# Variances of 16 tiles at a time in place of 8, with 40 places for X and 64 for G, in a graph-attention layer with layer norm

## The chip, the cores and the metric

The kernel runs on one core of one Trainium2 chip. The metric is the device time of one execution in microseconds (us). The core has five engines that run side by side and wait for each other on semaphores: TensorE (PE in the profile; its weight loads are PEld), VectorE (DVE), ScalarE (ACT), GpSimd (POOL) and SyncE (SP), and 16 DMA engines.

## What is computed

A graph has 50,000 nodes with 256 features and 25,000 edges, sorted by their destination. `dst`, `src` and `edge_attr` (128 wide) belong to the edges.

```python
h = x @ Wn.T + bn
e = edge_attr @ We.T + be
a = leaky_relu(sum((h[src] + e) * attn, axis=-1), 0.01)
a = exp(a - segment_max(a, dst)[dst])
a = a / (segment_sum(a, dst)[dst] + 1e-16)
out = relu(segment_sum(h[src] * a[:, None], dst))
y = x + out
result = (y - mean(y)) / sqrt(var(y) + 1e-5)      # over the 256 features of a node
```

## The kernel before, in words

The nodes are cut in two ways: into 313 spans of 160 nodes (index g), which take in the edges, and into 391 tiles of 128 nodes (index t), which are projected and normalized. A span has at most 128 edges. After a setup of some 95 us (edge terms, the place where each span's edges begin, the first scores) one loop over steps runs on every engine, and step t belongs to tile t. The order of the work on each engine is written out by hand as a function of t; between engines only semaphores connect it.

- POOL (`gather`, L717) fetches the x rows of a span's 128 sources into one of RG places of G with an indirect DMA. `gathered_to(t)` (L156) says how far it is by step t: 40 spans before the loop, then one a step for VAR + 4 steps, then nine in ten steps, and never more than RG ahead of the span that step t aggregates. A gather into a place waits until the aggregation that read it is done (L722).
- DVE (`scores`, L1123) multiplies a span's gathered rows with one vector to get its scores; it waits for gathers in fours (L1128). Scores are made in 12 batches (16 to 32 spans) ahead of the softmax, which runs in small pieces at fixed steps (`softmax`, L1288). From its result `weights` (L1355) makes a 128 x 160 matrix M for each span.
- PE (`aggregate`, L1020) multiplies G with M into A, ACT copies that to AT (`evacuate`, L863), ACT puts the bias in PSUM (`seed`, L872), and PE projects each tile (`project`, L1030).
- DVE takes the relu, adds x (`add_up`, L1395, at step t + 1; the result stays in X) and makes the statistics of the tile (`statistics`, L1406, at step t + 2).
- The variances are finished for VAR tiles at a time, in groups listed in VGROUPS (L165): 48 groups of 8, then one of 4 and one of 3. For a group that begins at tile t and has n tiles, DVE makes sums and apart at step t + n + 2 (L1417, L1419), square and var_n a step later (L1425, L1432), and var_e at the end of step t + n + 4 (L1438). At the same step t + n + 4 (ROOT_AT) POOL, behind the gathers of that step, waits for var_e and raises it to the power -0.5 (L752): this is rstd, called "the power" below. At step t + n + 6 DVE makes nmr from rstd (L1444), between `add_up` and `statistics`.
- ACT scales a tile in place (`apply`, L881) at step t + LAG, LAG = VAR + 7 = 15, behind the copies and seeds of that step; the first tile of each group waits for nmr (L883).
- SP (L619) stores four tiles (512 KB) as soon as their scaling is done, and after each store loads the four x tiles that take the place of the group stored before. X has RX places in XSLOTS = RX / 4 groups; the first XSLOTS groups are loaded ahead of the loop (L602 to L617).
- G is set to zero in ZERO_STEPS pieces by ACT in the setup (L818).

DVE's part of a step, in order:

```python
for g in range(made_to(t - 1), made_to(t)): weights(g)
scores(range(scored_to(t - 1), scored_to(t)))
...
add_up(t - 1)
if t in SUMS_AT: group_sums(...)
if t in SQUARE_AT: group_square(...)
if t in OFFSET_AT: group_offset(...)
statistics(t - 2)
if t in SQUARE_AT: group_variance(...)
if t - 1 in SQUARE_AT: group_base(...)
```

Of the kernel before, what the change touches and what calls it, by code (L numbers as in the profile page):

```python
# [77 lines left out]
EVEN = slice(5, 11)  # L78
AHEAD, SCORED_BEFORE = 26, 17

RG = 72
RA = 640
MR = 8
LEAD_M = 3
RX = 32
XGROUP = 4
XSLOTS = RX // XGROUP
XGROUPS = (NT + XGROUP - 1) // XGROUP
SEED_LEAD = 2
VAR = 8  # L90
STATS = 2 * VAR
JUNK = 8
ZERO_STEPS = 18
ZERO_BLOCKS = RG * KC // ZERO_STEPS


# [11 lines left out]
assert TB * TR == NM * MS  # L108
assert RG % 4 == 0 and NECH * ECH == EC and RA % SPAN == 0 and RA % P == 0


def by_pe(c):

    return 2 - c % 2


def need(t):

    return min((P * t + P - 1) // SPAN, NS - 1) if t >= 0 else -1
# [36 lines left out]
def gathered_to(t):  # L156

    if t < 0:
        return GATHERED_BEFORE
    early = min(t + 1, VAR + 4)  # L160
    return min(NS, max(need(t), 0) + RG, GATHERED_BEFORE + early + 9 * (t + 1 - early) // 10)

VGROUPS = [(t, VAR) for t in range(0, NT - VAR - 6, VAR)]  # L165
VGROUPS += [(VGROUPS[-1][0] + VAR, 4), (VGROUPS[-1][0] + VAR + 4, NT - VGROUPS[-1][0] - VAR - 4)]
SUMS_AT = [t + n + 2 for t, n in VGROUPS]
SQUARE_AT = [t + n + 3 for t, n in VGROUPS]
ROOT_AT = [t + n + 4 for t, n in VGROUPS]
OFFSET_AT = [t + n + 6 for t, n in VGROUPS]  # L170
LAG = VAR + 7
LAST_STEP = NT + LAG
# [23 lines left out]
def gnn_kernel(nc, x, src, dst, edge, Wn, bn, We, be, attn, out):  # L196
    with ExitStack() as ctx:
        def sb(name, shape, dt=F32):
            return ctx.enter_context(nc.sbuf_tensor(name, shape, dt))
# [4 lines left out]
        def sem(name):  # L204
            return ctx.enter_context(nc.semaphore(name))
# [33 lines left out]
        node0 = sb("node0", [P, TB])  # L239
        power = sb("power", [P, VAR])  # L240
        u_bc = sb("u_bc", [P, D])
# [69 lines left out]

        G = sb("G", [P, RG, D])
        M = sb("M", [P, MR, SPAN])
# [7 lines left out]
        AT = sb("AT", [P, KC, RA])  # L321
        X = sb("X", [P, RX, D])
        stats = sb("stats", [P, STATS, 6])
# [48 lines left out]
        def turned_edges(c):  # L372

            return X[:, c % 2, 0:by_pe(c) * P]
# [11 lines left out]
        def projected(j):  # L386
            return R[j % 4][:, 0:D]
# [53 lines left out]
        
        s_gather = [sem(f"s_gather{i}") for i in range(RG // 4)]
        s_score = sem("s_score")
# [230 lines left out]
        def _(pool):  # L674
# [42 lines left out]
            def gather(g):  # L717

                if g < RG and g % 4 == 0:
                    pool.wait_ge(s_gzero, g // 4 + 1)  # L720
# [91 lines left out]
        def _(act):  # L812
# [5 lines left out]
            def zero(i):  # L818
                act.activation(blocks[:, i * ZERO_BLOCKS:(i + 1) * ZERO_BLOCKS, :],  # L819
                               ones_sq[:, :].unsqueeze(1).broadcast_to([P, ZERO_BLOCKS, P]),  # L820
                               ACT.Copy, scale=0.0).then_inc(s_gzero, 1)
# [4 lines left out]
            for c in range(NECH):  # L826
# [4 lines left out]
                act.copy(turned_edges(c), turning[c % 2][:, 0:by_pe(c) * P]).then_inc(s_turned, 1)  # L831
                if c + ZERO_FIRST < ZERO_STEPS:
                    zero(c + ZERO_FIRST)
# [47 lines left out]
            def apply(t):  # L881
                if (t, VAR) in VGROUPS or t in (VGROUPS[-2][0], VGROUPS[-1][0]):
                    act.wait_ge(s_offset, [first for first, _ in VGROUPS].index(t) + 1)  # L883
                tile = X[:, t % RX, :]
                act.activation(tile, tile, ACT.Identity, bias=nmr[:, t:t + 1], scale=rstd[:, t:t + 1])\  # L885
# [217 lines left out]
        def _(dve):  # L1103
# [291 lines left out]
            def add_up(t):  # L1395

                dve.wait_ge(s_proj, t + 1)
                if t % XGROUP == 0:
                    q = t // XGROUP
                    parts = len(group_parts(x, q))  # L1400
                    dve.wait_ge(s_xin[q % XSLOTS], 16 * (q // XSLOTS + parts))
                tile = X[:, t % RX, :]
                dve.scalar_tensor_tensor(out=tile, in0=projected(t), scalar=0.0, in1=tile, op0=ALU.max,  # L1403
                                         op1=ALU.add).then_inc(s_y, 1)

            def statistics(t):  # L1406

                dve.wait_ge(s_y, t + 1)
                dve.bn_stats(stats[:, t % STATS, :], X[:, t % RX, :]).then_inc(s_stats, 1)  # L1409

# [204 lines left out]
```

## Time and profile before

| | us |
|---|---|
| median of 3 runs | 688.08 (686.82 to 690.05) |
| the profiled execution, its own time | 690.16 |
| its span, first to last instruction | 688.4 |
| busy: PE 597.7, DVE 612.2, ACT 515.8, POOL 431.7 | |

The profile comes from one execution, the profiled one. Busy times are shares of its span; an engine that waits for a semaphore is not busy. Durations of DVE instructions overlap: the next one starts before the one ahead of it has ended, so what an instruction costs is the distance to the start of the next. A line of a timeline gives start, duration, engine, line and operation, the names written and read, and in brackets the idle time ahead of it and what ended that.

### The profile page before, as it was taken

How to read it: one execution, taken by the hardware profiler on the slowest of the kernel's cores; microseconds unless marked ns; L12 is line 12 of the kernel's file. 1: busy time of each engine (PE TensorE's matmuls, PEld its weight loads, DVE VectorE, ACT ScalarE, POOL GpSimd, SP SyncE). 2: the span in 40 equal slices, each digit the busy share in tenths (PEclk: the TensorE clock that was granted, in tenths of full speed). 3: DMA queues.
4: the chain of work that ended last, by engine and by line, in shares of the span. 5: the costliest groups of instructions: out<-in, count | busy, mean ns of one | idle time of the engine just before them, and what ended most of it. 6: DMA issues, size and time to landing. Idle time of an engine off the chain costs nothing.

```text
span 688.4 us, 12491 instructions
## 1 busy us (share of the span) xinstructions
PE 597.7 (87%) x3105; PEld 523.8 (76%) x3105; DVE 612.2 (89%) x2682; ACT 515.8 (75%) x1166; POOL 431.7 (63%) x394
## 2 busy tenths in 40 slices
PE   1699258979989988989999999999998999999993
PEld 1588157869979877878778778887887878899992
DVE  1599479999999997899999899999989989999883
ACT  3552024778969876788889788888977989899997
POOL 3257577877778877568868877887887752111112
PEclk9999999999999999899999999999999999999998
DMA  9977574367867757568668677777876776665655
GB/s 257 367 244 254 111 247 155 109 209 214 255 216 233 225 186 237 157 192 264 208 205 253 211 239 231 237 237 213 250 239 196 230 219 193 191 207 187 205 180 174
DMA packets 137266, 148.63 MB, mean 216 GB/s; under 512 B 13928, under 2 KB 125695, under 8 KB 137194
## 3 DMA queue, kind: packets, MB, share of 16 engines
q1 hardware_dynamic: 117070, 119.09, 55.0%
q0 software_dynamic: 15536, 26.45, 13.8%
q10 hardware_dynamic: 4588, 2.28, 1.3%
q8 instruction: 27, 0.44, 0.3%
q14 instruction: 45, 0.37, 0.2%
HBM read 111.51 MB, written 56.41 MB: 244 GB/s over the span
## 4 chain that ended last, share of the span: by engine, by line
DVE 25%; PE 24%; POOL 24%; issue 19%; DMA 3%; ACT 2%; SPq 2%; POOLq 0%; ACTq 0%; DVEq 0%
POOL G L723 20%; PE R L1036 16%; PE A L1026 8%; DVE junk L1131 5%; DVE X L1403 4%; DVE stats L1409 4%; POOL rstd L752 3%; DVE M L1361 3%; DVE X L1118 2%; ACT X L885 1%; DVE ea_own L1118 1%; SPq L576 1%; DMA dsw<-ds_table,win_i 1%; DMA c_lin<-c_out 1%; DMA X<-in_L_gnn_Wn 1%
## 5 line engine op out<-in xcount | busy, mean ns | idle before, releaser
L1036 PE MATMUL R<-WT,AT 128*128 128x256 f32 x1564 | 413.7, 391 | 18.3 <-ACT AT L869 13.2
L723 POOL DMA_INDIRECT G<-in_x,srcidx x313 | 330.0, 1054 | 101.4 <-issue 89.0
L1036 PEld LDWEIGHTS R<-WT,AT 128*128 128x128 f32 x1564 | 277.5, 193 | 61.6 <-ACT AT L869 29.5
L878 ACT ACTIVATE R<-bn_all,has_col 128x256 f32<-128x256 f32 x391 | 186.9, 478 | 67.5 <-DVE X L1403 63.3
L885 ACT ACTIVATE X<-X,nmr,rstd 128x256 f32<-128x256 f32 x391 | 228.2, 587 | 9.8 <-DVE nmr L1444 9.7
L1026 PE MATMUL A<-M,G 128*128 128x160 f32 x1252 | 226.2, 304 | 0.7 <-DVE M L1361 0.7
L1026 PEld LDWEIGHTS A<-M,G 128*128 128x128 f32 x1252 | 208.5, 194 | 17.7 <-DVE M L1361 0.8
L1403 DVE SCALAR_TENSOR_TENSOR X<-R,X 128x256 f32<-128x256 f32 x391 | 160.0, 409 | 10.0 <-PE R L1036 9.6
L752 POOL TENSOR_TENSOR rstd<-var_e,power 128x8 f32<-128x8 f32 (+2 forms) x50 | 87.1, 1741 | 124.2 <-DVE var_e L1438 123.5
L1409 DVE BATCH_NORM_STATS2 stats<-X 128x6 f32<-128x256 f32 x391 | 161.1, 412 | 0.0
L869 ACT COPY AT<-A 128x320 f32<-128x320 f32 x313 | 129.0, 412 | 29.7 <-PE A L1026 23.3
L1131 DVE CUSTOM_DVE_ANT_0 junk<-G,u_bc 128x256 bf16<-128x256 f32 x313 | 127.8, 412 | 6.4 <-DMA G<-in_x,srcidx 6.3
L1361 DVE TENSOR_SCALAR M<-iota_f,drel,alpha_col 128x160 f32<-128x160 f32 x313 | 112.2, 359 | 0.1
L949 PEld LDWEIGHTS R<-v_col,X 128*128 128x128 f32 x118 | 29.2, 329 | 6.3 <-ACT X L831 6.3
L1018 PE MATMUL pS<-ident,alpha 32*128 32x32 f32 (+3 forms) x12 | 3.0, 248 | 32.7 <-DVE alpha L1346 32.7
L949 PE MATMUL R<-v_col,X 128*128 128x1 f32 x118 | 27.9, 329 | 2.2 <-ACT X L831 2.2
L1018 PEld LDWEIGHTS pS<-ident,alpha 32*128 32x128 f32 (+3 forms) x12 | 1.7, 140 | 35.5 <-DVE alpha L1346 35.4
L831 ACT COPY X<-pC 128x256 f32<-128x256 f32 x20 | 7.5, 374 | 26.9 <-PE pC L942 26.9
L1131 DVE DVE_READ_ACCUMULATOR2_ANT score<- 128x1 f32 x313 | 24.0, 77 | 0.0
L1444 DVE SCALAR_TENSOR_TENSOR nmr<-sums,rstd 128x8 f32<-128x8 f32 (+2 forms) x50 | 7.9, 159 | 14.6 <-POOL rstd L752 14.3
L861 ACT ACTIVATE w<-shifted 32x128 f32<-32x128 f32 (+3 forms) x12 | 3.7, 305 | 21.9 <-DVE shifted L1326 21.9
L819 ACT ACTIVATE G<-ones_sq 128x1024 f32<-128x1024 f32 x18 | 18.9, 1063 | 0.0
(149 smaller groups left out, 300.6 us busy)
## 6 DMA issues: line engine op xcount, KB each, us to landing
X<-in_x SPq DMA_DIRECT2D x97, 512.0 KB, 5.4
out<-X SPq DMA_DIRECT2D x97, 512.0 KB, 3.5
X<-in_edge_attr SPq DMA_DIRECT2D x21, 320.0 KB, 7.7
ea_own<-in_edge_attr SPq DMA_DIRECT2D x18, 320.0 KB, 7.0
G<-in_x,srcidx POOLq DMA_INDIRECT x313, 4.3
ds_table<-in_dst ACTq DMA_DIRECT2D x1, 1552.0 KB
ds_table<-in_src SPq DMA_DIRECT2D x1, 1552.0 KB
c_table<-c_lin SPq DMA_DIRECT2D x1, 1296.0 KB
```

Of the source, the lines that this page charges most:

```text
L723: pool.indirect_dma_start(G[:, g % RG, :], None, x, bass.IndirectOffsetOnAxis(ap=srcidx[:, g:g + 1], axis=0), bounds_check=N - 1, oob_is_e ...
L752: pool.tensor_tensor(rstd[:, group], var_e[:, group], power[:, 0:n], ALU.pow)\
L869: act.copy(AT[:, :, at:at + SPAN], A[g % 2][:, 0:KC * SPAN].rearrange("p (c n) -> p c n", c=KC))\
L878: act.activation(projected(t), bn_all[:, :], ACT.Copy, scale=has_col[:, t:t + 1])\
L885: act.activation(tile, tile, ACT.Identity, bias=nmr[:, t:t + 1], scale=rstd[:, t:t + 1])\
L949: mm = pe.matmul(pe_terms[:, at:at + 1], turned_edges(c - 1)[:, e * P:(e + 1) * P], v_col[:, :], start=True, stop=True)
L1026: mm = pe.matmul(A[g % 2][:, c * SPAN:(c + 1) * SPAN], G[:, g % RG, c * P:(c + 1) * P], M[:, g % MR, :], start=True, stop=True)
L1036: mm = pe.matmul(projected(t), AT[:, c, at:at + P], WT[:, c, :], start=False, stop=(c == KC - 1), skip_group_check=True)
L1131: dve.tensor_tensor_reduce(out=junk[:, g % JUNK, :], in0=G[:, g % RG, :], in1=u_bc[:, :], scale=1.0, scalar=0.0, op0=ALU.mult, op1=ALU.add ...
L1361: dve.tensor_scalar(M[:, g % MR, :], iota_f[:, :], drel[:, g:g + 1], alpha_col[:, g:g + 1], ALU.is_equal, ALU.mult).then_inc(s_M, 1)
L1403: dve.scalar_tensor_tensor(out=tile, in0=projected(t), scalar=0.0, in1=tile, op0=ALU.max, op1=ALU.add).then_inc(s_y, 1)
L1409: dve.bn_stats(stats[:, t % STATS, :], X[:, t % RX, :]).then_inc(s_stats, 1)
```

## The change

Four constants change. VAR = 16 makes groups of 16 tiles: 24 of them, and then the same last groups of 4 and 3. The steps of the group's instructions follow from it by the formulas above, with LAG = 23. X has 40 places, so 10 groups of four are loaded ahead of the loop, and the load behind a store is two groups further on. G has 64 places, and ACT zeroes them in 16 pieces of the same size as before. `gathered_to` has VAR and RG in it.

```diff
-RG = 72
+RG = 64
...
-RX = 32
+RX = 40
...
-VAR = 8
+VAR = 16
...
-ZERO_STEPS = 18
+ZERO_STEPS = 16
```

The formulas that read them stay as they are:

```python
early = min(t + 1, VAR + 4)
return min(NS, max(need(t), 0) + RG, GATHERED_BEFORE + early + 9 * (t + 1 - early) // 10)
...
VGROUPS = [(t, VAR) for t in range(0, NT - VAR - 6, VAR)]
VGROUPS += [(VGROUPS[-1][0] + VAR, 4), (VGROUPS[-1][0] + VAR + 4, NT - VGROUPS[-1][0] - VAR - 4)]
```

## Rows read from the trace of the kernel before

**Rows 1.** Chain that ended last, share of the span by line.

```profile
POOL G L723 20%; PE R L1036 16%; PE A L1026 8%; DVE junk L1131 5%; DVE X L1403 4%; DVE stats L1409 4%; POOL rstd L752 3%; DVE M L1361 3%; DVE X L1118 2%; ACT X L885 1%; DVE ea_own L1118 1%; SPq L576 1%; DMA dsw<-ds_table,win_i 1%; DMA c_lin<-c_out 1%; DMA X<-in_L_gnn_Wn 1%
```

**Rows 2.** Windows: us, each engine's busy time (instructions), PEclk, DMA share, GB/s.

```profile
400.00:440.00 40.00, 38.03 (x203) 32.88 (x202) 39.67 (x166) 33.96 (x79) 30.52 (x29) 1.00 0.74 223
600.00:640.00 40.00, 40.00 (x225) 36.51 (x224) 38.11 (x147) 37.56 (x87) 7.06 (x4) 1.00 0.68 209
```

**Rows 3.** Waits of POOL: engine, line, waited for, us in total, times, longest.

```profile
POOL G L723 <- issue: 89.0, 305, 0.3
```

**Rows 4.** Instructions of POOL by form: count, busy us, mean ns, idle before.

```profile
L723 POOL DMA_INDIRECT G<-in_x,srcidx x313 | 330.0, 1054 | 101.4 <-issue 89.0 <-DVE srcidx L1203 10.7 <-PE A L1026 1.7
L752 POOL TENSOR_TENSOR rstd<-var_e,power 128x8 f32<-128x8 f32 x48 | 85.2, 1775 | 121.7 <-DVE var_e L1438 121.0
...
L752 POOL TENSOR_TENSOR rstd<-var_e,power 128x4 f32<-128x4 f32 x1 | 1.0, 1009 | 2.0 <-DVE var_e L1438 2.0
...
L752 POOL TENSOR_TENSOR rstd<-var_e,power 128x3 f32<-128x3 f32 x1 | 0.8, 848 | 0.5 <-DVE var_e L1438 0.5
```

**Rows 5.** Timeline around the power at step 196, DVE and POOL.

```profile
404.43 0.14 DVE L1438 TENSOR_SCALAR var_e<-var_n 128x8 f32<-128x8 f32 x1
...
404.66 1.72 POOL L752 TENSOR_TENSOR rstd<-var_e,power 128x8 f32<-128x8 f32 x1 [0.27 <-DVE var_e L1438]
...
406.56 1.06 POOL L723 DMA_INDIRECT G<-in_x,srcidx  x1 [0.19 <-PE A L1026]
```

**Rows 6.** Timeline of DVE, var_e and nmr of the first and last group.

```profile
132.09 0.16 DVE L1438 TENSOR_SCALAR var_e<-var_n 128x8 f32<-128x8 f32 x1
...
134.86 0.16 DVE L1444 SCALAR_TENSOR_TENSOR nmr<-sums,rstd 128x8 f32<-128x8 f32 x1
...
569.36 0.16 DVE L1438 TENSOR_SCALAR var_e<-var_n 128x8 f32<-128x8 f32 x1
...
571.69 0.17 DVE L1444 SCALAR_TENSOR_TENSOR nmr<-sums,rstd 128x8 f32<-128x8 f32 x1
```

**Rows 7.** Waits of DVE.

```profile
DVE nmr L1444 <- POOL rstd L752: 14.3, 11, 2.3
...
DVE junk L1131 <- DMA G<-in_x,srcidx: 6.3, 3, 4.1
```

**Rows 8.** Instructions of DVE by form.

```profile
L1444 DVE SCALAR_TENSOR_TENSOR nmr<-sums,rstd 128x8 f32<-128x8 f32 x48 | 7.6, 159 | 12.9 <-POOL rstd L752 12.6
...
L1438 DVE TENSOR_SCALAR var_e<-var_n 128x8 f32<-128x8 f32 x48 | 8.1, 169 | 0.0
...
L1438 DVE TENSOR_SCALAR var_e<-var_n 128x3 f32<-128x3 f32 x1 | 0.2, 168 | 0.0
```

**Rows 9.** Timeline of DVE, nmr at the groups of steps 148 and 180.

```profile
335.01 0.17 DVE L1444 SCALAR_TENSOR_TENSOR nmr<-sums,rstd 128x8 f32<-128x8 f32 x1 [1.23 <-POOL rstd L752]
...
383.90 0.17 DVE L1444 SCALAR_TENSOR_TENSOR nmr<-sums,rstd 128x8 f32<-128x8 f32 x1 [2.29 <-POOL rstd L752]
```

**Rows 10.** Timeline of DVE, the first two instructions of a group.

```profile
414.01 0.15 DVE L1417 TENSOR_TENSOR sums<-stats 128x16 f32<-128x16 f32 x1
414.09 0.15 DVE L1419 TENSOR_TENSOR apart<-stats 128x8 f32<-128x8 f32 x1
```

**Rows 11.** Timeline of DVE, POOL and ACT at the end.

```profile
674.57 0.15 DVE L1438 TENSOR_SCALAR var_e<-var_n 128x8 f32<-128x8 f32 x1
...
674.80 1.64 POOL L752 TENSOR_TENSOR rstd<-var_e,power 128x8 f32<-128x8 f32 x1 [8.86 <-DVE var_e L1438]
...
675.62 8.70 ACT L885 ACTIVATE X<-X,nmr,rstd 128x256 f32<-128x256 f32 x17
...
676.65 0.16 DVE L1444 SCALAR_TENSOR_TENSOR nmr<-sums,rstd 128x8 f32<-128x8 f32 x1
```

**Rows 12.** The page's DMA issues: count, KB each, us to landing.

```profile
X<-in_x SPq DMA_DIRECT2D x97, 512.0 KB, 5.4
```

**Rows 13.** The page's groups, ACT in the setup.

```profile
L819 ACT ACTIVATE G<-ones_sq 128x1024 f32<-128x1024 f32 x18 | 18.9, 1063 | 0.0
```

## The prediction

> **What bounds the kernel now.** I read the chain that ended last first, then the waits, then the instructions by form, and last the timeline around the instructions that the change touches. The chain has no single owner: it passes between POOL's gathers, PE's projections and DVE [rows 1]. The windows tell why: in a stretch with gathers DVE is busy 39.67 of 40 us and PE 38.03, while after the last gather PE is busy 40.00 of 40 [rows 2]. So the kernel has two regimes. As long as scores are made, up to about step 310 of 391, DVE sets the pace, and whatever DVE does or waits for counts; after that PE sets it, and DVE has room.
>
> POOL is close behind DVE. A gather takes 1.054 us with 0.29 us (89.0 us over 305) ahead of it [rows 3, 4], so 1.35; nine gathers in ten steps and one power in eight steps make 8 x 0.9 x 1.35 + 1.78 + 0.46 = 11.9 us per eight steps (0.46 is the hand-over on both sides of the power, 0.27 and 0.19 [rows 5]). DVE's eight steps take 12.1 us: 437.3 us for the 288 steps from step 20 to step 308 [rows 6]. POOL so has 0.2 us to spare in eight steps, and where DVE has a quick stretch the power comes late. This is DVE's largest wait inside the loop: 14.3 us in 11 waits [rows 7], 12.6 us of it in the groups of eight [rows 8]. Two of the long ones are those of 1.23 and 2.29 us at the groups whose power stands at steps 148 and 180 [rows 9].
>
> **The change, part by part.** With groups of 16 the power stands at steps 20, 36, 52 and so on. Those are the steps of every second group of today (12, 20, 28 ...), with the same few DVE instructions around them. So half of the groups disappear, and the others do the same thing at the same step on 16 columns. The last two groups (4 and 3 tiles) stay.
>
> *Small DVE instructions.* A group costs six of them. Back to back they start 0.08 us apart, half their duration [rows 10], so about 0.075 each and 0.45 us a group. Up to step 308 there are 38 groups now and 19 then. Two of the 19 pairs lie where DVE waits for gathers anyway (below), which leaves 17 x 0.45 = 7.6 us. Widening shows no price in the rows: var_e takes 169 ns on 8 columns and 168 on 3 [rows 8]. Between 0 and 0.1 us a group I take 0.05: 0.8 us. Net **-6.8**.
>
> *The power.* It takes 848 ns on 3 columns, 1009 on 4 and 1775 in the mean on 8 [rows 4]; those that began with POOL idle took 1.64 and 1.72 [rows 5, 11]. From 3 to 4 columns it grows by 161 ns, which gives 1.009 + 12 x 0.161 = 2.94 us on 16; with the slope from 4 to the mean on 8, 0.191, it is 3.30. I take 3.05, nearer the undisturbed ones, because POOL will mostly be idle when var_e arrives. The Trainium skill, GPSIMD Engine Reference, section 3.1 (Elementwise — side-by-side cycle accounting), has a two-input elementwise operation on this engine at some 2.6 cycles an element; by that, eight more columns would be 17 ns and the power would stay under 1.8 us. The trace does not agree for this operation, at 161 ns a column.
>
> *The stall that it makes.* nmr needs the power and stands where it stood, one step and a half behind var_e. From the start of var_e to the place of nmr, stalls taken out, the 17 groups have between 2.11 and 2.92 us, in the mean 2.42; the first has 2.77, the last 2.33 with 0.12 of stall in it [rows 6]. The power starts 0.23 us after var_e's start [rows 5] and nmr 0.04 after its end, so nmr is free at 0.23 + 3.05 + 0.04 = 3.32 us, 0.90 us late in the mean: 17 x 0.90 = **+15.4**. A stall there holds up everything behind it on DVE: the statistics, the M and scores of the next tiles, and ACT's first apply of the group. Nothing covers it as long as DVE sets the pace. With 2.94 or 3.30 it would be 13.5 or 19.6.
>
> *The stalls that go.* The 12.6 us of today come from a late POOL [rows 8], not from a long power. Per 16 steps POOL will need 14.4 x 1.35 + 3.05 + 0.46 = 22.9 us against 24.3, a margin of 1.4 in place of 0.4; from step 211 on the ring of 64 lets only 0.8 gathers a step through, and the margin is 3.5. So **-12.6**, and back come the two late groups before step 211 that are groups of the new kernel too, 1.23 + 2.29 less one margin of 1.1: **+2.4** (bounds 0 and 6, half of today's).
>
> *Gathers.* DVE waits 6.3 us in 3 waits for gathers, 4.1 the longest [rows 7]; by the timeline two of them are for gathers queued behind the powers at steps 108 and 116. The first group goes, so two powers with hand-overs (4.5 us) between the power at step 100 and that gather become one (3.5): about **-0.8** (0 to -2); the new stalls at 100 and 116 disappear in these waits. The two more gathers of the early steps (20 at one a step in place of 12) shift the schedule by 0.8 of a gather: nothing. The ring of 64: scores run 48 places ahead of the aggregation and wait in fours, 52; the gathers run 64 ahead, so 12 places or 15 steps, over 20 us, remain for a gather to land. Hidden; without that cover DVE would wait as it does in those 6.3 us.
>
> *X and the moved scaling.* A tile is scaled and stored eight steps later, and X has eight more places, so a load still has 11 steps to land; one takes 5.4 us [rows 12]. SP's queue has the same 98 stores and 98 loads, each load one store further on; the two more loads ahead of the loop move 1 MB that was moved later. Nothing, at most 4 us if they held up the first gathers, against which stands that scores have a lead of 14 places there. Two zeroing steps less on ACT (1.063 us each [rows 13]) lie in the setup, whose chain has no such line [rows 1]: nothing, at most a gain of 2.1.
>
> *The end.* After the last projection ACT has only scaling left: 17 applies in one run of 8.70 us [rows 11], the end of the span four microseconds behind it. That run becomes 25 long, and nothing overlaps the eight more: 8.70 / 17 = 0.51 each, so +4.1. And the group of 16 tiles 368 to 383 needs its power just there: var_e at 674.57 gives nmr at 674.57 + 3.32 = 677.9 where it was 676.65 [rows 11], +1.2. **+5.3**, the surest part.
>
> *Between step 310 and the end* three groups pay the longer power while PE sets the pace: 0, at most 2.
>
> Sum: -6.8 + 15.4 - 12.6 + 2.4 - 0.8 + 5.3 = **+2.9 us**. The profiled execution has a span of 688.4 us and took 690.16; the runs' median is 688.08, 2.1 under it. On the median that is **691.0 us**, 0.4% above before. About 0.5%, 3.4 us, is what a measurement of this kernel can tell from no change, so the forecast is: no difference that shows, on the slow side of it.
>
> **Rivals.**
> 1. *Slower: the power of 16 is dear.* At 3.30 us (the slope to the mean on 8) the stalls are 19.6 and the end +5.6: 691.0 + 4.2 + 0.3 = 695.5. For it speaks that today's mean on 8 columns lies 0.1 us above the undisturbed ones [rows 4, 5, 11], so that something slows a part of them; against it, that most of the new ones will start on an idle POOL. Each 0.1 us of the power is worth 17 x 0.1 + 0.1 = 1.8 us, so it decides from about 3.08 us on. Chance 0.38.
> 2. *Faster: the power hardly grows.* At 1.78 us nmr is free 2.05 us after var_e, before DVE gets there, and POOL is never late: -6.8 - 12.6 - 2 + 4.1 = -17.3, 670.8. This is what the rate of the Trainium skill, GPSIMD Engine Reference, section 3.1, would make of it. Against it stand the three widths [rows 4]. Chance 0.05.
> 3. *Faster: the new stalls are mostly hidden*, because half of them fall where DVE would have waited for PE or a gather in any case: -7.7, so 683.3. Against it: DVE is busy 39.67 of 40 us [rows 2]. Chance 0.07.
> 4. *The ring of 64 binds* and DVE waits for gathers after step 211. At one wait of 2 us for each batch of 32 that is left, three of them, and the stalls beside: 697. Against it are the 12 places. Chance 0.04.
>
> That leaves 0.46 for the forecast. From these: faster by over 0.5% 0.12, within 0.5% 0.46, slower 0.42. The range takes in rivals 1 and 4 and the forecast's own bounds below (power 2.94, lateness 0: 691.0 - 1.9 - 2.4 = 686.7; then half of the setup's gain): 685.5 to 698. It leaves out rivals 2 and 3.
>
> **What would show it.** The form 128x16 of the power at 3.0 to 3.1 us; 24 of them; DVE's wait nmr <- rstd 15 to 20 us in about 20 waits of 0.9 each, in place of 11 longer and shorter ones; ACT's last run of applies 23 to 25 long, some 12 us, and the span's end 5 us later behind the last projection; DVE's wait for gathers not above 6.3 us; in a stretch like 400 to 440 us the same number of statistics, within 2%. A power under 2.5 us, or a wait nmr <- rstd under 8 us, would make the prediction wrong on the fast side; waits for G or X above 10 us on the slow side.

## The result, and the profile after

The changed kernel takes 684.65 us in the median of 20 runs, the kernel before 689.5 in as many: a ratio of 0.9935, with a 95% interval from 0.992 to 0.995, so 0.65% faster. A second comparison (experiment 6) gave 0.9947 (0.9929 to 0.9966). The forecast was 691.0, 0.4% slower, with a range from 685.5: the time lies under the range, and on the other side.

The profiled execution has a span of 683.7 us. The page's line of engines and its chain by line:

```profile
PE 595.6 (87%) x3105; PEld 521.7 (76%) x3105; DVE 601.7 (88%) x2538; ACT 513.5 (75%) x1164; POOL 417.2 (61%) x370
...
POOL G L723 18%; PE R L1036 17%; PE A L1026 9%; POOL rstd L752 6%; DVE junk L1131 4%; DVE stats L1409 4%; DVE X L1403 4%; DVE M L1361 3%; ACT X L885 2%; DVE X L1118 2%; DVE ea_own L1118 1%; SPq L576 1%; DMA dsw<-ds_table,win_i 1%; DMA X<-in_L_gnn_Wn 1%; DMA c_lin<-c_out 1%
```

DVE is busy 10.5 us less than the 612.2 of before, and in the chain the power on POOL (L752) has doubled its share, 3% to 6% [rows 1]. So DVE has less to do and waits longer for the power. The instructions of POOL by form, then var_e on DVE by form:

```profile
L752 POOL TENSOR_TENSOR rstd<-var_e,power 128x16 f32<-128x16 f32 x24 | 72.6, 3027 | 128.3 <-DVE var_e L1438 128.0
...
L752 POOL TENSOR_TENSOR rstd<-var_e,power 128x4 f32<-128x4 f32 x1 | 1.0, 1007 | 1.8 <-DVE var_e L1438 1.8
```

```profile
L1438 DVE TENSOR_SCALAR var_e<-var_n 128x16 f32<-128x16 f32 x24 | 4.1, 171 | 0.0
```

The power takes 3.03 us on 16 columns, where 8 took 1.78 [rows 4]; var_e takes 171 ns on 16, where 8 took 169 [rows 8]. One instruction pays by the column, the other does not. Around step 196, where [rows 5] showed the old power, the timeline of DVE and POOL now reads:

```profile
397.94 0.14 DVE L1438 TENSOR_SCALAR var_e<-var_n 128x16 f32<-128x16 f32 x1
...
398.17 2.98 POOL L752 TENSOR_TENSOR rstd<-var_e,power 128x16 f32<-128x16 f32 x1 [0.28 <-DVE var_e L1438]
...
401.18 0.17 DVE L1444 SCALAR_TENSOR_TENSOR nmr<-sums,rstd 128x16 f32<-128x16 f32 x1 [0.65 <-POOL rstd L752]
```

Power and hand-over end 0.65 us after DVE has come to nmr. This happens in every group, as DVE's waits show (us in total, times, longest); the second fence is the same row for the stretch up to 566 us, through step 310:

```profile
DVE nmr L1444 <- POOL rstd L752: 24.0, 26, 2.5
DVE X L1403 <- PE R L1036: 10.4, 22, 1.4
...
DVE junk L1131 <- DMA G<-in_x,srcidx: 2.3, 2, 2.1
```

```profile
DVE nmr L1444 <- POOL rstd L752: 17.5, 19, 2.5
```

Against [rows 7], the wait for the power grew from 14.3 us in 11 waits to 24.0 in 26, and the wait for gathers fell from 6.3 us to 2.3. The second was forecast as next to nothing. The end of the kernel, timeline of DVE, POOL and ACT:

```profile
665.40 0.16 DVE L1438 TENSOR_SCALAR var_e<-var_n 128x16 f32<-128x16 f32 x1
...
665.64 2.90 POOL L752 TENSOR_TENSOR rstd<-var_e,power 128x16 f32<-128x16 f32 x1 [18.16 <-DVE var_e L1438]
...
668.57 0.17 DVE L1444 SCALAR_TENSOR_TENSOR nmr<-sums,rstd 128x16 f32<-128x16 f32 x1 [1.00 <-POOL rstd L752]
...
668.78 11.40 ACT L885 ACTIVATE X<-X,nmr,rstd 128x256 f32<-128x256 f32 x23 [1.24 <-DVE nmr L1444]
```

The last group's power comes 1.00 us late, and then ACT makes 23 applies in one run of 11.40 us, where it made 17 in 8.70 [rows 11]. From the last add_up to the end of the span it is 14.7 us, before 11.3.

### The profile page after: what moved, and what is told of

It reads as the page before. It is cut to its first block, busy times and chain, and to the rows that moved or that the text cites. A ratio compares the mean times of both kernels' runs of the same rounds, so it can differ in the third digit from the quotient of the medians.

```text
span 683.7 us, 12321 instructions
## 1 busy us (share of the span) xinstructions
PE 595.6 (87%) x3105; PEld 521.7 (76%) x3105; DVE 601.7 (88%) x2538; ACT 513.5 (75%) x1164; POOL 417.2 (61%) x370
## 4 chain that ended last, share of the span: by engine, by line
PE 26%; POOL 25%; DVE 24%; issue 17%; DMA 3%; ACT 3%; SPq 2%; POOLq 0%; ACTq 0%; DVEq 0%
POOL G L723 18%; PE R L1036 17%; PE A L1026 9%; POOL rstd L752 6%; DVE junk L1131 4%; DVE stats L1409 4%; DVE X L1403 4%; DVE M L1361 3%; ACT X L885 2%; DVE X L1118 2%; DVE ea_own L1118 1%; SPq L576 1%; DMA dsw<-ds_table,win_i 1%; DMA X<-in_L_gnn_Wn 1%; DMA c_lin<-c_out 1%
## 5 line engine op out<-in xcount | busy, mean ns | idle before, releaser
L1036 PE MATMUL R<-WT,AT 128*128 128x256 f32 x1564 | 412.2, 390 | 15.4 <-ACT AT L869 13.1
L1026 PEld LDWEIGHTS A<-M,G 128*128 128x128 f32 x1252 | 207.5, 193 | 17.5 <-DVE M L1361 0.8
L1403 DVE SCALAR_TENSOR_TENSOR X<-R,X 128x256 f32<-128x256 f32 x391 | 160.3, 410 | 10.7 <-PE R L1036 10.4
L752 POOL TENSOR_TENSOR rstd<-var_e,power 128x16 f32<-128x16 f32 (+2 forms) x26 | 74.5, 2866 | 130.6 <-DVE var_e L1438 130.4
L1444 DVE SCALAR_TENSOR_TENSOR nmr<-sums,rstd 128x16 f32<-128x16 f32 (+2 forms) x26 | 4.5, 174 | 24.0 <-POOL rstd L752 24.0
L1118 DVE CUSTOM_DVE_ANT_0 X<-X,v_bc 128x128 f32<-128x128 f32 x73 | 16.7, 287 | 0.1
```

What stands on the lines that cost most here:

```text
L752: pool.tensor_tensor(rstd[:, group], var_e[:, group], power[:, 0:n], ALU.pow)\
L1026: mm = pe.matmul(A[g % 2][:, c * SPAN:(c + 1) * SPAN], G[:, g % RG, c * P:(c + 1) * P], M[:, g % MR, :], start=True, stop=True)
L1036: mm = pe.matmul(projected(t), AT[:, c, at:at + P], WT[:, c, :], start=False, stop=(c == KC - 1), skip_group_check=True)
```

## The experiments

Each ratio stands against the kernel before on the same chip, with its 95% interval. "The loop" is the time from the first to the last add_up (L1403), which a view by line gives as first and last start; for the kernel before (minimum, median, maximum ns; first and last start):

```profile
L1403 DVE SCALAR_TENSOR_TENSOR X<-R,X x391: 348/412/429, 98.2 to 677.1; 128x256 f32<-128x256 f32 x196
```

So its loop takes 578.9 us.

**1. The places alone.**

```diff
-RG = 72
+RG = 64
-RX = 32
+RX = 40
-ZERO_STEPS = 18
+ZERO_STEPS = 16
```

> The kernel before with the places of the change alone: X 40, G 64, 16 zeroing pieces, groups still of 8. Theory A (the gain of the change is made in the loop, by the groups; the rings count only through POOL, which from step 211 on has fewer gathers to issue): the setup is as long as before, DVE's wait nmr <- rstd falls from 12.6 to some 7 us because the late powers after step 211 go, and the time is 3 to 6 us under before. Theory B (the 3 us by which the loop began earlier in the changed kernel come from two zeroing pieces less or from the two loads more): the first add_up comes about 3 us earlier than before, at 95 us, in this kernel too. Theory C (the smaller ring hurts): DVE waits for gathers over 10 us, time above before.

Measured: 688.21 us, ratio 0.9957 (0.9936 to 0.9977), so some 3 us faster. DVE's waits:

```profile
DVE nmr L1444 <- POOL rstd L752: 10.0, 10, 2.3
DVE junk L1131 <- DMA G<-in_x,srcidx: 7.6, 3, 4.5
```

The wait for the power fell from 14.3 to 10.0 us (in the groups of eight from 12.6 to 8.4, where some 7 had been expected), and the loop began at 98.9 us, not at 95; it takes 575.7 us. Theory A holds: with fewer gathers let through after step 211, POOL is on time for more powers. B and C fall.

**2. The changed kernel with nmr one step later.**

```diff
-OFFSET_AT = [t + n + 6 for t, n in VGROUPS]
+OFFSET_AT = [t + n + 7 for t, n in VGROUPS]
-LAG = VAR + 7
+LAG = VAR + 8
```

> The changed kernel with nmr one step later (step t + n + 7) and scaling at step 24. Theory A (DVE sets the pace and each wait nmr <- rstd is paid in full): the wait falls from 24.0 us to under 3, and the time falls by 14 to 18 us, to 667 to 671. Rival (the waits are mostly hidden: PE or POOL would have held DVE up there anyway): the wait goes and the time falls by less than 6 us, with DVE waiting for PE or for gathers instead.

Measured: 671.5 us, ratio 0.972 (0.9697 to 0.9743); against the changed kernel, whose ratio is 0.9935 to 0.9947, that is 2.2% less, 15 to 16 us. DVE's waits:

```profile
DVE nmr L1444 <- POOL rstd L752: 3.3, 7, 1.0
DVE junk L1131 <- DMA G<-in_x,srcidx: 2.7, 4, 2.1
```

20.7 us of waiting went, 15 to 16 us of time came back. The loop takes 556.0 us, 17.8 less than in the first profile of the changed kernel, and the end is 1.1 us longer: the waits for the power were paid almost in full, as DVE did not wait elsewhere instead. The rival falls.

**3. The kernel before with nmr one step later.** The same edit on groups of 8.

> The kernel before with nmr one step later and scaling at step 16, groups of 8. Theory A: the late powers have 1.45 us more, so of the 12.6 us of waiting some 2 are left, and the time falls by 9 to 11 us, plus 0.5 for one more apply in the end: 679 to 681. Rival (POOL's lateness only moves on: what DVE gains, POOL lacks, and the next power is later still): the wait stays above 8 us and the time falls by less than 4.

Measured: 681.91 us, ratio 0.9861 (0.9838 to 0.9883), 9.7 us faster. DVE's waits:

```profile
DVE nmr L1444 <- POOL rstd L752: 8.8, 9, 1.2
...
DVE junk L1131 <- DMA G<-in_x,srcidx: 6.2, 4, 2.3
```

The time is as theory A had it, the wait is not: in the groups of eight 7.3 of 12.6 us are left, not 2. So POOL's lateness does move on in part, as the rival had it, and only 5.5 of the 9.7 us are wait for the power that went. The rest is not explained.

**4. The kernel before with 20 early gathers.** Only `gathered_to` changes, by the amount that the new VAR changes it:

```diff
-    early = min(t + 1, VAR + 4)
+    early = min(t + 1, VAR + 12)
```

> The kernel before with 20 gathers at one a step ahead of the slower pace, in place of 12, as the change has it; nothing else. Theory A (the wait of 4.1 us for a gather near step 110 is one gather queued behind one power: the 0.8 gather of shift puts it ahead of the power): DVE's wait for gathers falls from 6.3 to 2 to 4 us and the time by 1 to 3 us. Rival (the wait is a slow landing of that transfer, which the order on POOL does not change): wait and time as before, within 1 us.

Measured: 684.61 us, ratio 0.9912 (0.9888 to 0.9937), 7.0 us faster. DVE's waits:

```profile
DVE nmr L1444 <- POOL rstd L752: 13.7, 11, 2.5
...
DVE junk L1131 <- DMA G<-in_x,srcidx: 1.1, 2, 0.6
```

The wait for gathers fell from 6.3 to 1.1 us: gather 139 goes out ahead of the power at step 108, as theory A has it, and 2.5 us ahead of SP's transfers. The time fell by more than the 1 to 3 us of theory A. In the kernel before, a shift of 0.8 of a gather so is worth as much as the whole change (the two intervals overlap).

**5. The changed kernel with 12 early gathers**, the shift taken back:

```diff
-    early = min(t + 1, VAR + 4)
+    early = min(t + 1, VAR - 4)
```

> The changed kernel with 12 gathers at one a step ahead of the slower pace, as before, in place of 20. Theory A (what counts is how many powers stand ahead of an awaited gather in POOL's queue; with groups of 16 no power stands at step 108, so 139 goes out early either way, and only gather 146 falls behind the power at step 116): 1 to 2 us slower than the changed kernel, DVE's wait for gathers 3 to 4 us. Rival (the lead of the early gathers itself is worth the 7 us that it gave the kernel before): 5 to 7 us slower than the changed kernel, and DVE's wait for gathers back at 6 us.

Measured: 689.27 us, ratio 0.9982 (0.9965 to 0.9999); the changed kernel beside it took 687.31, so 2.0 us less. DVE's waits:

```profile
DVE nmr L1444 <- POOL rstd L752: 26.4, 26, 2.5
...
DVE junk L1131 <- DMA G<-in_x,srcidx: 2.1, 2, 1.7
```

The time goes with theory A, but its wait does not: 2.1 us, not 3 to 4. The loop (98.7 to 672.0, 573.3 us) is no longer than in the changed kernel (573.8 and 575.5, experiment 6), so the 2.0 us show no place in the profile. Gather 139, SP's two transfers and the score that needs the gather:

```profile
267.86 1.01 POOL L723 DMA_INDIRECT G<-in_x,srcidx  x1 [0.30 <-issue]
...
269.72 0.37 SPq L623 DMA_DIRECT2D out<-X  x1
...
270.14 0.51 SPq L600 DMA_DIRECT2D X<-in_x  x1
...
271.57 0.41 DVE L1131 CUSTOM_DVE_ANT_0 junk<-G,u_bc 128x256 bf16<-128x256 f32 x1
```

No power stands ahead of the gather, it goes out 1.86 us ahead of the store, and the score does not wait. So in the changed kernel this wait is gone without the early gathers too. Set in a row, the kernels say: places alone 0.9957, places and groups of 16 with the old gathers 0.9982, all together 0.9935 to 0.9947. The step from 8 to 16 tiles on its own lies at +0.25%, with intervals that overlap: no gain that shows.

**6. The changed kernel once more.** 

> The changed kernel once more, unchanged. If the 3 us by which its loop began earlier in the profile belong to the change, the first add_up comes at 95 to 96 us again and the time is 0.5 to 0.8% under before; if they are scatter of the setup's transfers, it comes at 97 to 99 us, and the loop from the first to the last add_up takes 573 to 575 us again, against 578.9 before.

Measured: 687.31 us, ratio 0.9947 (0.9929 to 0.9966). The add_up line (minimum, median, maximum ns; first and last start) of the first and of this profile:

```profile
L1403 DVE SCALAR_TENSOR_TENSOR X<-R,X x391: 348/413/432, 95.2 to 669.0; 128x256 f32<-128x256 f32 x196
```

```profile
L1403 DVE SCALAR_TENSOR_TENSOR X<-R,X x391: 349/414/427, 99.1 to 674.6; 128x256 f32<-128x256 f32 x196
```

The loop takes 573.8 and 575.5 us, but it begins at 95.2 and at 99.1. The 3 us that the first profile had won ahead of the loop are scatter: over all profiles the first add_up comes between 96.2 and 99.6 us with 18 zeroing pieces and between 95.2 and 99.5 with 16, six profiles each, 97.8 and 98.2 in the mean.

**7. Scaling catches up before the end.** Experiment 2 with groups of 8 from tile 304 on, and one more apply in every seventh step from step 328:

```diff
+    extra = 0 if t < 328 else min(8, (t - 328) // 7 + 1)
+    return min(NT, max(0, t + 1 - LAG + extra))
```

> The changed kernel with nmr a step later, groups of 8 again from tile 304 on, and ACT scaling one tile more in every seventh step from step 328 until it is 16 steps behind. Theory A (the 5 us at the end are eight applies that nothing overlaps, and ACT has 2.4 us in 40 free in the last stretch): the end behind the last add_up takes 11 to 12 us in place of 15.8, and the time is 3 to 4 us under the kernel with nmr a step later, some 667 to 668. Rival (ACT is full there, so the applies that are done earlier hold up seeds and copies and PE): the last stretch gets longer by what the end gets shorter, no gain.

Measured: 670.59 us, ratio 0.9699 (0.9671 to 0.9727), not told apart from the 0.972 of experiment 2. ACT's last run on its timeline:

```profile
657.61 7.47 ACT L891 ACTIVATE X<-X,nmr,rstd 128x256 f32<-128x256 f32 x15 [0.43 <-DVE nmr L1450]
```

It is 15 applies, 7.47 us, in place of 23; yet from the last add_up to the end it is 13.2 us, not 11 to 12. From the last add_up to the last apply it is 8.1 us in place of the 12.4 of experiment 2, so the applies did get shorter as theory A has it. But from the last apply to the end it is 5.1 us in place of 3.4, and the loop takes 557.5 us in place of 556.0: most of the 4 us did not arrive. In experiment 1, also with 40 places, the last apply is 6.1 us ahead of the end, in the kernel before 4.1; why is open.

**8. Groups of 8 with everything else that helped**, nmr a step later and 20 early gathers. 

> The kernel before with 20 early gathers and nmr one step later, groups of 8 and places as before: everything that helps except groups of 16. Theory A: the gains of the two edits overlap in part, 691.6 - 7.0 - 9.7 + 2 = 677, so groups of 16 with nmr a step later (671.5) still gain some 5 us, which is 19 x 0.4 us of small instructions and POOL's relief less 4 to 5 us at the end. Rival (groups of 16 give nothing once gathers and nmr are well placed): 671 to 673.

Measured: 676.14 us, ratio 0.979 (0.9763 to 0.9818), as theory A had it. Groups of 16 together with the new places are worth 0.7%, 5 us, once nmr stands late enough (0.972); the places by themselves had given 0.4% in experiment 1, and what of the 0.7% is theirs was not measured.

**9. The kernel before once more, and with scaling one step later.**

> The kernel before once more, unchanged, for a second profile beside the first. If its waits belong to the kernel, the wait for the gather of span 139 is 4 us again, nmr waits some 12 to 14 us in all, and the loop from the first to the last add_up takes 577 to 581 us; if they are scatter, one of these is off by more than 3 us. The first profiles of the two kernels differ in the loop and the end by 1 to 2 us less than the medians do: a longer loop here, 581 or more, would close that.

> The kernel before with scaling one step later (LAG 16) and nothing else, so that SP's store and load of 1 MB, which went out 0.02 and 0.44 us after gather 139, go out about 1.5 us later. Theory A (gather 139 landed 6.2 us after its issue because these transfers were put in beside it): it lands after 3 to 4.5 us, DVE's wait at span 136 falls from 4.1 to about 2 us, and the time falls by 1 to 2 us, as one more apply at the end (0.5 us) takes a part back. Rival (the wait comes from the power ahead of the gather alone): the wait stays at 4 to 4.5 us, the time rises by 0.5 us.

```diff
-LAG = VAR + 7
+LAG = VAR + 8
```

The kernel before: 692.14 us in its one run; its loop takes 580.7 us (98.3 to 679.0), after 578.9 in the first profile; DVE waits 13.8 us for the power and 8.2 for gathers. So both belong to the kernel. With LAG 16: 688.42 us, ratio 0.9966 (0.9949 to 0.9982). Here is the timeline of POOL, SP and DVE around gather 139 in the kernel before, then with LAG 16, then in the changed kernel:

```profile
267.09 1.71 POOL L752 TENSOR_TENSOR rstd<-var_e,power 128x8 f32<-128x8 f32 x1 [0.31 <-DVE var_e L1438]
...
268.99 1.07 POOL L723 DMA_INDIRECT G<-in_x,srcidx  x1 [0.19 <-issue]
...
269.01 0.37 SPq L623 DMA_DIRECT2D out<-X  x1
...
269.43 0.51 SPq L600 DMA_DIRECT2D X<-in_x  x1
...
275.15 0.43 DVE L1131 CUSTOM_DVE_ANT_0 junk<-G,u_bc 128x256 bf16<-128x256 f32 x1 [4.11 <-DMA G<-in_x,srcidx]
```

```profile
268.77 1.06 POOL L723 DMA_INDIRECT G<-in_x,srcidx  x1 [0.19 <-issue]
...
271.07 0.37 SPq L623 DMA_DIRECT2D out<-X  x1
...
271.49 0.51 SPq L600 DMA_DIRECT2D X<-in_x  x1
271.63 0.42 DVE L1131 CUSTOM_DVE_ANT_0 junk<-G,u_bc 128x256 bf16<-128x256 f32 x1 [0.81 <-DMA G<-in_x,srcidx]
```

```profile
266.51 1.01 POOL L723 DMA_INDIRECT G<-in_x,srcidx  x1 [0.30 <-issue]
...
268.37 0.37 SPq L623 DMA_DIRECT2D out<-X  x1
...
268.79 0.51 SPq L600 DMA_DIRECT2D X<-in_x  x1
...
270.21 0.41 DVE L1131 CUSTOM_DVE_ANT_0 junk<-G,u_bc 128x256 bf16<-128x256 f32 x1
```

In the kernel before the gather goes out at 268.99, right behind a power, and in the same instant (0.02 and 0.44 us later) SP sends a store and a load of 512 KB each. The score that needs it starts 6.16 us after the issue. With LAG 16 the gather stands behind the power in the same way, SP comes 2.3 us later, and 2.86 us are enough. So 3.3 of the 4.1 us were the company of the transfers, not the place in the queue. Experiment 3, which has LAG 16 too, says the same: SP 2.30 us behind the gather, the score 2.79 us behind it. But with LAG 16 the next critical gather, 147, goes out 0.13 us ahead of a store, its score waits 3.56 us, and the sum stays at 7.4:

```profile
DVE nmr L1444 <- POOL rstd L752: 13.1, 11, 2.3
...
DVE junk L1131 <- DMA G<-in_x,srcidx: 7.4, 4, 3.6
```

Theory A holds for the gather. Its time came about too, but not by this: the waits in sum stayed as they were (20.5 us; 20.6 and 22.0 in the kernel before), and the loop, 580.1 us, is no shorter than the 578.9 and 580.7 of the kernel before.

## Why the prediction was wrong

**Small instructions**: forecast -6.8. DVE's busy time fell by 10.5 us in 24 groups, 0.44 each; 19 of them lie where DVE sets the pace: -8.3, an estimate from the busy time. The price of one was right; setting aside two groups and 0.05 us each for the wider form was too careful by this estimate.

**The power**: forecast 3.05 us, measured 3.03. From 8 to 16 columns it grows by 157 ns each, so the fastest rival, a power that hardly grows, falls. The rate of the Trainium skill (GPSIMD Engine Reference, section 3.1), which that page measured on an add, does not hold for this operation.

**The waits for the power**: forecast +15.4 - 12.6 + 2.4 = +5.2. Up to step 310 they grew from 12.6 [rows 8] to 17.5, +4.9. That they are paid by the time was shown by experiment 2.

**Gathers, the step that failed.** "About -0.8": the prediction took the wait for gather 139 as a place in POOL's queue alone, and priced one power less ahead of it. Measured: the wait fell by 4.0 us (6.3 to 2.3) in the first pair of profiles and by 4.4 (8.2 to 3.8) in the second. The time fell with it, and at one place, as the add_ups of tiles 108 and 112 show, before and then after:

```profile
267.54 0.41 DVE L1403 SCALAR_TENSOR_TENSOR X<-R,X 128x256 f32<-128x256 f32 x1
...
278.43 0.40 DVE L1403 SCALAR_TENSOR_TENSOR X<-R,X 128x256 f32<-128x256 f32 x1
```

```profile
266.90 0.41 DVE L1403 SCALAR_TENSOR_TENSOR X<-R,X 128x256 f32<-128x256 f32 x1
...
273.33 0.40 DVE L1403 SCALAR_TENSOR_TENSOR X<-R,X 128x256 f32<-128x256 f32 x1
```

That is 10.89 us before and 6.43 after; the second profiles give 10.88 and 6.41. The wait was long because the gather went out together with SP's transfers: 3.3 of its 4.1 us (experiment 9). With groups of 16 the power at step 108 is gone. Counted from the add_up of tile 100, gather 139 goes out after 11.9 us in place of 13.5, and 1.86 us ahead of SP's store in place of 0.02, and its score does not wait. The places alone do not do this (experiment 1: 11.12 us between these add_ups); groups of 16 do it with 12 early gathers as well (experiment 5: 6.43).

Of the early gathers the prediction said "shifts the schedule by 0.8 of a gather: nothing". At this place that held, though the same shift gives the kernel before 7.0 us (experiment 4): either edit takes this wait away, and the other then finds nothing left of it. That the new order would come out clear of SP at gather 139 is in none of the rows that the prediction read. At gather 147 it still meets the transfers and waits 2.1 us.

That DMAs started by POOL and by SP run on the same 16 DMA engines and interleave is what the Trainium skill says (DMA: Bandwidth & Descriptors, Issuing engines are not separate DMA queues). The trace fits that: 6.16 us beside 1 MB, 2.86 without.

The wait also shows in the clock. Windows of the kernel before, 2 us each (PE, PEld, DVE, ACT and POOL busy, granted clock, DMA share, GB/s):

```profile
272.00:274.00 2.00, 1.30 (x8) 0.98 (x6) 0.00 (x0) 0.00 (x0) 1.69 (x2) 1.00 0.99 346
274.00:276.00 2.00, 0.00 (x0) 0.00 (x0) 0.85 (x4) 0.05 (x1) 1.40 (x2) 0.85 0.23 70
276.00:278.00 2.00, 1.43 (x4) 1.19 (x5) 2.00 (x8) 1.59 (x4) 1.62 (x2) 0.50 0.30 85
```

DVE stands still, PE runs dry, and when work is there again PE's granted clock is 0.50, the lower of its two levels (1.2 GHz). In the changed kernel it stays at 1.00 in these windows. A price of it does not show in the time: the four steps lost 4.46 us for a wait of 4.11, and the next four, from tile 112 to 116, take 6.00 us before and 6.06 after.

**The places**: the waits that they take away (4.2 of the 12.6 us in experiment 1) were counted in the -12.6, and the time of experiment 1 (3 us) fits.

**The end**: forecast +5.3, "the surest part", and 0 (at most 2) for the stretch from step 310 to the end. From the last add_up to the end of the span it grew by 3.4 only: ACT's last run has 23 applies, not 25. The stretch from tile 310 to 390 grew by 1.7 (104.3 to 106.0), since the late powers of the last groups hold up DVE: with nmr a step later (experiment 2) it takes 104.1. Together that is 5.1, so two misses nearly cancel.

Together the measured terms give -8.3 + 4.9 - 4.0 + 5.1 = -2.3, and the loop and the end of the profiles fell by 1.7 (first pair) and 2.0 us (second pair). Of the 5.2 us between this and the forecast of +2.9, gathers are 3.2 and small instructions 1.5. The medians say -4.9 and -3.7. The 1.4 to 2.6 us that are left are in none of these terms; one execution cannot show them, since its setup alone scatters by some 4 us (the first add_up comes between 95.2 and 99.1 us in two profiles of the same kernel). That part stays open.

## What to carry to other kernels

Where a profile shows a wait of several microseconds for a small transfer, look at what else was sent in the same instant before pricing the wait as a place in a queue: here a shift of 1.5 us was worth 4 us and more. A constant that appears in several formulas makes several changes, and their prices need not add: the early gathers gave 7.0 us where the wait was still there, and no time that the loop shows where groups of 16 had already taken it away. And when one engine's result is awaited at a fixed step, a longer instruction asks for a later step: that edit gained three times what the change did.

## What the runs showed of the hardware

A gather of 128 rows whose issue falls within 0.13 us of a store and a load of 512 KB each is late: in six cases the score that waited for it started 5.22 to 6.53 us after its issue (the kernel before in both profiles, experiments 1 and 3, twice with LAG 16), against 2.79 and 2.86 where gather 139 stood 2.3 us ahead of them (experiment 3, LAG 16). Six gathers that followed a store by 0.75 to 1.17 us were late as well, 4.88 to 6.41 us.

The power on POOL grows almost linearly with the columns, 848, 1009, 1775 [rows 4] and 3027 ns on 3, 4, 8 and 16.
